# Chunked state-space scan: 96-row decay differences, D times x as a diagonal product on TensorE, y copied by ScalarE and turned in its own bank

## The diff under test

- The difference matrix becomes one product per bank. The turned sums get rows of ones beside the rows of sums, and the moving operand (`steps_of`, 96 rows) holds the negated selector and, in diagonal blocks that SyncE copies in by DMA for every pair of chunks, the sums themselves. The causal mask is dropped: VectorE multiplies C times B by a triangle of ones (`triangle`), and `mix` takes the minimum of the exponential and 1 before it multiplies.
- All fronts use bank 2; the turned y goes to bank 3 instead of the second half of bank 4.
- D times x is added on TensorE by a product with a diagonal matrix, in fp32, accumulated with the products within the chunk; ScalarE copies the sum out (`copy_outputs`) in place of VectorE's `skip`.
- Projections 3 and 4 of the next batch move from the loop's step 3 to step 2, the last tap of item 1 from step 2 to step 1, and the statistics of y from step 3 to step 2.
- The buffers of the core's own rows are allocated after the layer.

The diff, without the declarations of semaphores and the allocation order ("..." marks what is left out):

```diff
-        sel = sb("sel", [P, MH * P], BF16)
-        nsel = sb("nsel", [P, MH * P], BF16)
-        mask = sb("mask", [P, 4, P], BF16)
+        steps_of = sb("steps_of", [96, 2, 2, MH * P], BF16)
+        bct = sb("bct", [P, 2, P])
+        dparD = sb("dparD", [P, 2, P])
         yT = sb("yT", [P, DI])
         acc = sb("acc", [P, 3, N])
         xc = sb("xc", [P, 2, 2, N])
...
-        PROJECTED = [(0, 1), (2,), (), (3, 4)]
+        PROJECTED = [(0, 1), (2,), (3, 4), ()]
...
-        TAPPED = [((0, 1), (0, 2), (0, 3)), ((1, 1), (1, 2)), ((1, 3),), ()]
+        TAPPED = [((0, 1), (0, 2), (0, 3)), ((1, 1), (1, 2), (1, 3)), (), ()]
...
+
+            sp.wait_ge(prep, 1)
+            slots = steps_of[:, :, :, :].rearrange("p u c k -> p (u c) k")
+            sp.dma_start(slots[:, 1:4, :], slots[:, 0:1, :].to_broadcast([96, 3, MH * P])).then_inc(spread, 16)
+            sp.wait_ge(spread, 16)
+            for q in range(NT // 2):
+                if q < 4:
+                    sp.wait_ge(cum_copied, 1)
+                else:
+                    sp.wait_ge(rest_copied, q // 4)
+                if q >= 2:
+
+                    sp.wait_ge(diff, 2 * q - 2)
+                for h in range(MH):
+                    sp.dma_start(steps_of[MH + h:96:32, q % 2, :, h * P:(h + 1) * P],
+                                 cumT[h:96:32, 2 * q * P:(2 * q + 2) * P].rearrange("p (c t) -> p c t", c=2)).then_inc(diagonal[q % 2], 16)
         @block.tensor
         def _(pe):
...
                 pe.wait_ge(steps, 14)
-                pe.wait_ge(cs_cleared, 1)
+                pe.wait_ge(ones_set, 3)
...
                     mm.then_inc(cum_turned, 1)
             def sums_copied():
-                pe.wait_ge(prep, 3)
                 pe.wait_ge(cum_copied, 1)
-                pe.wait_ge(cum_cleared, 1)
             RATES = [turned_rows, cumulative_sums, turn_sums, sums_copied]
...
+                pe.wait_ge(triangled, ci)
+                T = banks[2]
                 for m in range(2):
                     pe.transpose(T[:, m * P:(m + 1) * P], xc[:, u, m, cols], w("ident"))
...
+                q2 = ci // 2
+                if ci % 2 == 0:
+                    pe.wait_ge(diagonal[q2 % 2], 16 * MH * (q2 // 2 + 1))
                 pe.wait_ge(decay, ci + 1)
-                cum = cumT[:, bass.ds(ci * P, P)]
+                cum = cumT[0:96, bass.ds(ci * P, P)]
                 for q in range(2):
-                    pe.matmul(banks[q], cum, nsel[:, q * 512:(q + 1) * 512], start=True, stop=False)
-                    pe.matmul(banks[q], idb[:, :], mask[:, :, :].rearrange("p a b -> p (a b)"), start=False, stop=False)
-                    for h in range(4):
-                        k = 4 * q + h
-                        mm = pe.matmul(banks[q][:, h * P:(h + 1) * P], sel[:, k * P:(k + 1) * P], cum, start=False, stop=(h == 3))
+                    mm = pe.matmul(banks[q], cum, steps_of[:, q2 % 2, ci % 2, q * 512:(q + 1) * 512], start=True, stop=True)
                 mm.then_inc(diff, 1)
...
+                for m in range(2):
+                    pe.matmul(banks[4][:, m * P:(m + 1) * P], dparD[:, m, :], xc[:, u, m, cols], start=(m == 0), stop=False)
                 pe.wait_ge(mixed, ci + 3)
                 for h in range(MH):
                     j, q = h % 4, h // 4
-                    mm = pe.matmul(banks[4][32 * j:32 * j + 32, q * P:(q + 1) * P], xdt[:, p, h * MHD:(h + 1) * MHD], Eb[:, p, h, :], start=True, stop=True)
+                    mm = pe.matmul(banks[4][32 * j:32 * j + 32, q * P:(q + 1) * P], xdt[:, p, h * MHD:(h + 1) * MHD], Eb[:, p, h, :], start=False, stop=(q == 1))
                 mm.then_inc(intra, 1)
             def chunk_turn(ci):
-                pe.wait_ge(skipped, (ci + 1) * 2)
+                pe.wait_ge(skipped, ci + 1)
+                pe.wait_ge(y_used, ci + 2)
                 for m in range(2):
-                    mm = pe.transpose(banks[4][:, DI + m * P:DI + (m + 1) * P], yT[:, m * P:(m + 1) * P], w("ident"))
+                    mm = pe.transpose(banks[3][:, m * P:(m + 1) * P], yT[:, m * P:(m + 1) * P], w("ident"))
                 mm.then_inc(y_sums, 1)
...
-                act.activation(xt[:, p, :], banks[2 + p][:, 0:DI + 16], ACT.Copy).then_inc(xt_ready, 1)
+                act.activation(xt[:, p, :], banks[2][:, 0:DI + 16], ACT.Copy).then_inc(xt_ready, 1)
+
+            def copy_outputs(ci):
+
+                act.wait_ge(intra, ci + 1)
+                act.activation(yT[:, :], banks[4][:, 0:DI], ACT.Copy).then_inc(skipped, 1)
             def chunk_decay(ci):
...
                         chunk_decay(ci)
+                    if scan:
+                        copy_outputs(ci - 1)
                     if proj and c < 2 and (scan or c):
                         for k in PROJECTED[c]:
...
@@ -2149,8 +2172,12 @@
                     if t % TPG < TPG - 1:
                         normalise(dve, t).then_inc(normed, 1)
                 dve.tensor_copy(idb[:, :], w("ident"))
-                dve.tensor_copy(mask[:, :, :], w("negT").unsqueeze(1).to_broadcast([P, 4, P])).then_inc(prep, 1)
+                for m in range(2):
+                    dve.tensor_scalar(dparD[:, m, :], w("ident"), w("dparT")[:, m:m + 1], None, ALU.mult).then_inc(diagonals, 1)
                 dve.memset(cs, 0.0).then_inc(cs_cleared, 1)
+                dve.wait_ge(cs_cleared, 1)
+                for part in range(3):
+                    dve.memset(cs[:, :, 32 * part + MH:32 * part + 2 * MH], 1.0).then_inc(ones_set, 1)
                 for k, j in TAPPED[0] + TAPPED[1] + TAPPED[2]:
                     other_tap(0, 0, k, j)
...
-                dve.tensor_scalar(nsel[:, :], sel32[:, :], -1.0, None, ALU.mult).then_inc(prep, 1)
+                dve.tensor_scalar(steps_of[:, 0, 0, :], sel32[0:96, :], -1.0, None, ALU.mult).then_inc(prep, 1)
             def sums():
...
+            def triangle(ci):
+
+                p = ci % 2
+                dve.wait_ge(xt_ready, ci + 1)
+                dve.tensor_tensor(bct[:, p, :], banks[2][:, DI + 16:DI + 16 + P], w("tri"), ALU.mult).then_inc(triangled, 1)
+
             def mix(b, c):
                 ci = b * 4 + c
                 p = c % 2
+                triangle(ci)
                 dve.wait_ge(decay, ci + 2)
-                bcs = banks[2 + p][:, DI + 16:DI + 16 + P].unsqueeze(1).to_broadcast([P, MH, P])
-
-
-                dve.wait_ge(xt_ready, ci + 1)
-                dve.tensor_tensor(Eb[:, p, :, :], Eb[:, p, :, :], bcs, ALU.mult).then_inc(mixed, 1)
+
+
+                dve.wait_ge(triangled, ci + 1)
+                dve.scalar_tensor_tensor(Eb[:, p, :, :], Eb[:, p, :, :], 1.0, bct[:, p, :].unsqueeze(1).to_broadcast([P, MH, P]),
+                                         ALU.min, ALU.mult).then_inc(mixed, 1)
             row = lambda t, ci: t[:, ci, :]
...
-            def skip(b, u, c):
-
-                ci = b * 4 + c
-                dve.wait_ge(intra, ci + 1)
-                for m in range(2):
-                    half = slice(m * P, (m + 1) * P)
-                    dve.scalar_tensor_tensor(yT[:, half], xc[:, u, m, c * P:(c + 1) * P], w("dparT")[:, m:m + 1], banks[4][:, half],
-                                             ALU.mult, ALU.add).then_inc(skipped, 1)
-
             def finish(ci):
                 b, c = divmod(ci, TPG)
-                own = banks[4][:, DI:2 * DI]
+                own = banks[3][:, 0:DI]
...
                         advance(b, c)
-                        skip(b, u, c)
                     if scan and c < TPG - 1:
                         mix(b, c + 1)
-                    if scan and c == TPG - 1:
-
-                        measure(max(b * 4 - 1, 0), TPG if b else TPG - 1)
+                    if scan and c == TPG - 2:
+
+                        measure(max(b * 4 - 2, 0), TPG if b else TPG - 2)
                     if proj and scan:
                         for k, j in TAPPED[c]:
                             other_tap(b + 1, v, k, j)
```

More of the change, by code:

```diff
@@ L105, in fused_macaron_kernel @@
         load_inputs(env, x_in, w_in, own_in)
+        tgate_rnn(env, "r0", weights=True)
+        mamba(env)
         own = dict(env, NT=TPG, X=sb("own_X", [P, TPG, D]), XN=sb("own_XN", [P, TPG, D]),
                    XT=sb("own_XT", [P, TPG * P]), MV=sb("own_MV", [P, TPG, 2]))
-        tgate_rnn(env, "r0", weights=True)
-        mamba(env)
         own.update(attention_tiles(own, ctx), WE=sb("WE", [P, E_COLS]), experts_landed=ctx.enter_context(nc.semaphore("experts_landed")))
@@ L1774, in mamba_scan @@
         raw, steps, act_done, cum_sums, cum_turned, cum_copied = (sem(n) for n in ("raw", "steps", "act_done", "cum_sums", "cum_turned", "cum_copied"))
-        cs_cleared, cum_cleared, logged = sem("cs_cleared"), sem("cum_cleared"), sem("logged")
+        cs_cleared, ones_set, logged = sem("cs_cleared"), sem("ones_set"), sem("logged")
         weights_ready, rest_copied = sem("weights"), sem("rest_copied")
+        spread, diagonal = sem("spread"), [sem(f"diagonal{i}") for i in range(2)]
```

(22 more changed lines are left out.)

## The computation

```python
zxbcdt = u @ W_in.T
z0, x0 = zxbcdt[..., :D_INNER], zxbcdt[..., D_INNER:2 * D_INNER]
xBC = silu(causal_conv(zxbcdt[..., 3 * D_INNER:3 * D_INNER + D_XBC], taps=4))
dt = softplus(zxbcdt[..., -NHEADS:] + dt_bias);  A = -exp(A_log)
x, Bm, Cm = split(xBC)                 # x: B, L, 8 heads, 32

def step(h, inp):
    x_t, B_t, C_t, dt_t = inp
    h = exp(dt_t * A) * h + dt_t * x_t * B_t
    y_t = einsum('bhpn,bn->bhp', h, C_t) + D_param * x_t
    return h, y_t
y = scan(step, 0, ...)
y = layernorm(y) * ln_gamma + ln_beta
y = sigmoid(y @ W_gate.T + b_gate) * y
return concat([silu(z0) * x0, y]) @ W_out.T
```

## Where the time went without the edit

| | before |
|---|---|
| median of 3 runs | 834.96 us (831.42 to 836.27) |
| the profiled execution | 833.91 us; its slowest core's span 832.1 us |
| cores' spans | 824.4 to 832.1 us |
| PE (matmul) busy | 647.6 us (78%) |
| PE weight load busy | 386.4 us (46%) |
| VectorE (DVE) busy | 527.6 us (63%) |
| ScalarE (ACT) busy | 356.2 us (43%) |
| GpSimd (POOL) busy | 206.3 us (25%) |
| DMA, mean | 16 GB/s |
| products within a chunk (line 1940), first and last start | 139.6 and 317.5 us |

### Its profile

One profiled execution on the slowest core, in us unless ns is written; L12 is line 12 of the kernel. 1 busy time (PEld: TensorE's weight loads), 2 busy tenths in 40 slices (PEclk: granted clock), 3 DMA queues, 4 the chain that ended last, 5 costly groups with the idle time before them and its releaser, 6 DMA issues. The chain is left out here.

```text
span 832.1 us, 10805 instructions; the slowest of 8 cores (824.4 to 832.1 us)
## 1 busy us (share of the span) xinstructions
PE 647.6 (78%) x3649; PEld 386.4 (46%) x3649; DVE 527.6 (63%) x1437; ACT 356.2 (43%) x586; POOL 206.3 (25%) x289
## 2 busy tenths in 40 slices
PE   0999668999999996998896967996684506767975
PEld 0786354454455453776784542222352303433443
DVE  5466974778877776452685667872668478266622
ACT  1454355666666663332454321465223332222541
POOL 0200313444443341443841160000013104000000
PEclk9999778999999996999899885898696556566986
DMA  9100000000000000000300003000000000020000
GB/s 272 48 0 1 0 26 1 2 1 2 1 2 1 1 2 0 1 1 1 102 1 1 1 1 67 1 1 2 0 1 0 0 0 1 0 48 21 3 1 13
DMA packets 5503, 13.06 MB, mean 16 GB/s; under 512 B 1128, under 2 KB 4040, under 8 KB 5064
## 3 DMA queue, kind: packets, MB, share of 16 engines
q1 hardware_dynamic: 5016, 9.38, 4.1%
q10 hardware_dynamic: 432, 2.99, 1.3%
HBM read 9.25 MB, written 0.26 MB: 11 GB/s over the span
## 5 line engine op out<-in xcount | busy, mean ns | idle before, releaser
L1637 DVE TENSOR_REDUCE a_mx<-PS 128x1 f32<-128x512 f32 (+3 forms) x128 | 68.5, 584 | 28.8 <-PE PS L1467 17.2
L1577 ACT ACTIVATE a_Pb<-PS 128x1024 f32<-128x1024 f32 (+3 forms) x64 | 52.9, 865 | 67.5 <-PE PS L1502 35.3
L1887 PE MATMUL PS<-XT,W 128*128 128x512 f32 (+1 forms) x112 | 61.7, 663 | 0.0
L476 ACT ACTIVATE r_gates<-PS,W 128x256 f32<-128x256 f32 x96 | 41.0, 474 | 46.8 <-PE PS L433 44.7
L1465 PE MATMUL PS<-Ks,Qs 128*128 128x512 bf16 (+3 forms) x128 | 46.6, 417 | 13.3 <-DMA Ks<-a_kparts 9.5
L2220 DVE TENSOR_TENSOR XN<-XN,PS 128x1024 f32<-128x1024 f32 x32 | 38.7, 1211 | 20.5 <-ACT ms_xt L2032 17.9
L427 PE MATMUL PS<-XT,W 128*128 128x256 f32 x192 | 49.6, 396 | 1.6 <-DMA own_slot<-own 1.6
L433 PE MATMUL PS<-r_c,W 128*128 128x256 f32 x192 | 47.8, 386 | 0.0
L2039 ACT ACTIVATE XN<-PS 128x1024 f32<-128x1024 f32 x32 | 32.9, 1029 | 24.9 <-PE PS L1919 24.8
L427 PEld LDWEIGHTS PS<-XT,W 128*128 128x128 f32 x192 | 37.9, 199 | 7.6 <-DMA own_slot<-own 2.0
L1500 PE MATMUL PS<-Qs,Ks 128*128 128x512 bf16 (+3 forms) x128 | 35.9, 358 | 5.7 <-DMA Qs<-a_mT 4.9
(11 more groups left out here) (406 smaller groups left out, 1582.0 us busy)
## 6 DMA issues: line engine op xcount, KB each, us to landing
W<-w ACTq DMA_DIRECT2D x1, 1900.0 KB, 16.9
W<-w SPq DMA_DIRECT2D x1, 1900.0 KB, 20.7
WE<-e SPq DMA_DIRECT2D x1, 1536.0 KB, 11.0
Qs<-a_qparts SPq DMA_DIRECT2D x12, 112.0 KB
Ks<-a_kparts SPq DMA_DIRECT2D x12, 112.0 KB
X<-x SPq DMA_DIRECT2D x2, 512.0 KB, 7.6
X<-x ACTq DMA_DIRECT2D x2, 512.0 KB, 8.0
r_w_raw<-q SPq DMA_DIRECT2D x1, 560.0 KB, 7.9
```

The costliest lines, as they stand in the source:

```text
L476: act.activation(gates[:, h_, k, :], banks[3 * h_ + k][:, 0:HALF], fn, bias=w(b)).then_inc(gate_ready, 1)
L1577: act.activation(Pb[:, kt % 2, 2 * pair:2 * pair + 2, q0:N], PS[:, 2 * pair:2 * pair + 2, q0:N], ACT.Exp).then_inc(exped, 1)
L1637: take(kind, n, lambda bank: dve.tensor_reduce(mx[:, g % 2, qt * JH + j:qt * JH + j + 1], bank[:, 0:cols], AX_X, ALU.max))
L1887: pe.matmul(banks[6 + (7 * v + k) % 2][0:rows, :], env["W"][:, a:a + rows], XT[:, bass.ds(b * N, N)], start=True, stop=True).then_inc(p1_f ...
```

## A guess before measuring

The prediction took TensorE to bound the scan. To 835 us it added 8 for longer batch periods and 10 for lost clock, 853 in full, and took 850 us, range 832 to 862.

## Timing with the edit

Change in run time: +6.9%.

| | before | changed |
|---|---|---|
| time, median | 833.31 us (4 runs) | 890.67 us (4 runs, 889.78 to 892.5) |
| ratio | | 1.069 (95% interval 1.0645 to 1.073) |
| span of the profiled slowest core | 832.1 us | 890.3 us |
| scan, first to last products within a chunk | 139.6 to 317.5 | 152.1 to 378.8 |
| PE / weight load / DVE / ACT / POOL busy, us | 647.6 / 386.4 / 527.6 / 356.2 / 206.3 | 677.1 / 399.8 / 519.5 / 368.1 / 217.0 |

The kernel is 57 us slower.

The account below looks back on a forecast made before the run.

Parts of the forecast that it names:

- the price of the clock: Behind the hand-over's idle, TensorE's next four projection passes take 3.42 us instead of 1.99: 1.4 us per batch, 10 us.
- TensorE bounds the scan: In the scan, TensorE was said to be the limit: busy 21.00 of 22 us at a granted clock of 1.00.
- The differences get 0.88 us cheaper per chunk, the diagonal products add 0.5: TensorE's work on each chunk of the scan: net 0.38 us less, four times that being 1.5 us per batch.
- 1 to 1.5 us more per batch from waits for Y that end: TensorE in the scan: ended waits for Y save another estimated 1 to 1.5 us, leaving about 20.6 us per batch.
- At the hand-over ScalarE's copy waits for the last products and delays the Silu, and the projections that covered this are gone, so TensorE idles 4.2 us: Between batches, after chunk 3: copy 0.4 us, then 3.8 us from table load to front, about 4.2 us idle.
- The period grows by 1.1 us without the clock: Per batch of the scan: 20.6 us work plus 4.2 us idle make 24.8, so 8 us more in seven batches.
- As the clock may not fall each time: At the hand-overs: the reason given for taking 850 us instead of the full sum of 853.
- The start gains and loses about 1 us: At the start of the scan: gains and losses of about 1 us each.
- The strongest other side: At the hand-over: ScalarE early enough, idle below 2 us, savings count fully: 2 us per batch, 821 us; faster given 0.18.

## Looking back

### Why the prediction had the direction and the place right and the size wrong

The prediction said 850 us (832 to 862); the changed kernel takes 890.67 us. The main cause of the loss is the new order at the hand-over between two batches of four chunks: TensorE has nothing to do for 4.27 us while ScalarE loads the Silu table and computes four Silu for the next batch, and afterwards its clock stays at half, mostly for 10.2 us. The order alone, put into the old kernel, took 875.82 to 881.75 us against 832.57 to 836.71, a ratio of 1.052 where the whole change has 1.069. The step of the prediction that failed is the price of the clock: 1.4 us per batch were put down, and 4.7 were measured. Point by point:

- "TensorE bounds the scan": right. It was busy 21 of 22 us there, and of the 57 us lost 48.8 lie in the scan, where TensorE waited or ran at half clock.
- "The differences get 0.88 us cheaper per chunk, the diagonal products add 0.5": nearly. The differences measured 0.44 us (from 1.32), the diagonal products 0.64 us. Net that is 0.24 us per chunk, 1.0 us per batch and not 1.5.
- "1 to 1.5 us more per batch from waits for Y that end" (in the old kernel the products within a chunk wait until VectorE has read the turned y from their bank): too much. The old kernel had one such wait per batch, here on core 3, and 3.8 us of it in the whole scan:

```profile
154.94 0.65 PE L1940 MATMUL PS<-XN,ms_xdt 128*32 128x128 f32 x16 [0.54 <-DVE mb_Y L2255]
```

  TensorE's work between two gaps went from 23.2 us (a period of 23.66 less a gap of 0.46) to 21.7 (with the gap filled by products that nobody reads, 26.01 less 3.72 of them and 0.62 idle). Of these 1.5 us the cheaper instructions are 1.0 and the wait that ended is 0.54.
- "At the hand-over ScalarE's copy waits for the last products and delays the Silu, and the projections that covered this are gone, so TensorE idles 4.2 us": right, 4.27 us at all seven hand-overs. With the copy moved behind the Silu the gap was 2.35 us, in the old kernel with the new order it was 3.12.
- "The period grows by 1.1 us without the clock": 2.35 us (26.01 against 23.66). The sum had taken the upper of its two figures for the waits, where 0.54 came, 0.5 us for diagonal products that take 0.64, and it left the old gap of 0.46 us in TensorE's work.
- "The clock falls behind the gap and costs 1.4 us per batch, 10 us in all": this is the term that failed, by size. It was read off one place of one core of the old trace, where 3.11 us of idle were followed by 3.4 us at half clock, and the prediction took the loss of the first four projection passes for the whole loss. Core 5 of the same trace already showed more: behind the same 3.11 us its clock was at half for 6.8 us, and its first period was 26.20 us where core 3 had 24.89. In the changed kernel the gaps of 4.27 us were followed by 10.2 us at half clock in 50 of 56 cases, seven on each core, and by 3.4 or 4.9 us in the others; ten microseconds at half clock are five of lost work. With the gap filled, the front came every 26.01 us instead of every 30.72: 4.7 us per batch, 33 us in seven.
- "As the clock may not fall each time": it fell behind every gap of 4.27 us. In the runs with smaller gaps, of 1.2 to 2.4 us, it fell only behind some.
- "The start gains and loses about 1 us": the first front comes 5.2 us later (median of the cores). TensorE waited 5.65 us, on two cores 3.7, where the kernel waits for the copies of the diagonals, eight DMA issues of 0.70 us on one queue. With the order alone in the old kernel, on another chip, the first front came at 135.1 us against 134.1 in the old kernel on the first chip, so some 4 of the 5.2 us belong to the new instructions; no run isolates the copies. The profiled slowest core was later still, 12 us, because on it TensorE ran at half clock for 40 us before that front, 24 on the slowest core before; core 0 of the old kernel had 31.
- "The strongest other side: the idle stays below 2 us, and 821 us": with the two projections put back and the copy behind the Silu, and every new instruction kept, the fronts stopped waiting for the Silu, but the time only equalled the old kernel's (ratio 1.001, 0.993 to 1.009). What kept the gain away was a new wait of 1.4 us for GpSimd per batch, the half clock behind some of these waits, and the later start. Where the clock was kept the period was 23.26 us, 0.4 below the old kernel's 23.66.

The sum in measured terms, for the scan of the slowest core (48.8 us longer): six periods are 7.06 us longer each (30.72 less 23.66), 42 us; the rest lies in the first period (27.80 against 24.89) and in the last batch, where the half clock behind the seventh gap falls. By cause, seven hand-overs at 4.7 us are 33 us of clock, and seven at 2.35 us are 16 of longer period (the gap 3.8 us longer, TensorE's work 1.5 us shorter). Over the medians of the eight cores the scan's first products come 7.9 us later, the scan is 47.6 us longer and what lies behind it 1.9 us longer. Of the 57 us, 45 came with the order alone; in the remaining 12 the scan is 6 us longer (225.5 us against 219.6, medians of the cores) and the start is later.

Of the clock the Trainium skill, "TensorE: Matmul & The Clock Gate", section "Part 1: The HAM clock gate", says that half clock is the default and that activity releases it. The traces agree in part: with the gap filled the clock stayed at 1.00 from the first hand-over to the end of the scan, and it was at half behind each gap of 4.27 us, but there it mostly stayed at half for 10.2 us while TensorE worked without a break. The same section calls the ramp's penalty less than 1% of a typical kernel's span. A single half-clock phase here is within that (4.7 of 890 us, 0.5%); it comes back behind seven gaps, and the seven are 33 us, 3.7%.

### What to carry to other kernels

Where one engine bounds a stage, look first at what it does while the other engines hand over from one round to the next: two projections, 1.98 us together, that seemed movable were the cover of ScalarE's table load and four Silu, and moving them, with one convolution tap and the statistics, cost 45 us. Price a gap on TensorE as the gap plus half of the half-clock time behind it, and read that time from windows of the granted clock up to where it is back at 1.00, not from the first slow instructions. An operation that is taken off a busy engine lands in the program order of another, and what stands behind it there waits for its inputs too.

### What the runs showed of the hardware

- The same gap can be followed by different things. By the granted clock: behind 3.12 us idle, 10.2 us at half clock (34 of 56 cases) or 3.4 (21); behind 2.35 us, 6.8 us (24 of 56) or none (31). With the two projections put back, a gap of 1.52 us was followed by half clock where one of 2.33 us on the same core was not; 7 to 8 us ahead of both lay a gap of 1.4 us with 3.4 us at half clock behind it. With the copy moved too, gaps of 1.38 us with no other idle time of over 0.3 us in the 18 us before them were followed by 6.8, 3.4 or 0 us at half clock. Length of the gap alone does not decide it. While the clock was at half TensorE had work all the time (with the order alone in the old kernel 11.00 of 11 us busy at a mean clock of 0.53).
- GpSimd's weighing (`ms_xdt`, 128 x 256, from SBUF) took at most 0.63 us in the kernel before and up to 1.68 us in the changed one, where the mix of VectorE has both inputs in SBUF instead of one in PSUM. The lines of this tile's view, of the kernel before and of the changed one (ns, shortest, median and longest):

```profile
L2092 POOL TENSOR_TENSOR ms_xdt<-ms_xt,mb_dt x32: 612/615/618, 135.3 to 312.6; 128x256 f32<-128x256 f32 x32
```

```profile
L2118 POOL TENSOR_TENSOR ms_xdt<-ms_xt,mb_dt x32: 613/616/1672, 147.6 to 373.7; 128x256 f32<-128x256 f32 x32
```

  It is long, over 1 us, in 14 of 32 cases on every core, and in all 14 it runs beside the new mix. In the kernel before, 16 of 32 weighings ran beside the old mix and none was long. The Trainium skill, "SBUF — State Buffer", section "Who interferes with whom", says that a VectorE instruction with two SBUF inputs contends with a GpSimd instruction that reads SBUF; the trace agrees. No run changed the mix's operands alone, so the cause is read from the traces and the page, not isolated.
- A small DMA issue on SyncE's queue (1.5 KB, three partitions) took 0.70 us, and the next started 0.75 us after it: of eight in a row the last started 5.4 us after the first (131.79 and 137.18 us), and the products that wait for all eight started at 139.00 us.
